# Adding weighted expert rows to the residual in DRAM with an accumulating scatter

**Trace summary.** The page is one execution under the profiler, slowest core; times in us unless marked ns, Lnnn a source line. Parts: engine busy times, 40 slices in busy tenths (PEclk is TensorE's granted clock), DMA queues, the critical chain, the costliest instruction groups (busy, mean ns, idle before and its releaser), DMA issues.

```text
span 331.5 us, 7042 instructions
## 1 busy us (share of the span) xinstructions
PE 266.4 (80%) x2054; PEld 231.7 (70%) x2055; DVE 188.9 (57%) x598; ACT 123.8 (37%) x357; POOL 114.7 (35%) x149
## 2 busy tenths in 40 slices
PE   2869999999999999997623399999999999993000
PEld 1657677878786878775413399999999999993000
DVE  1323344857586767644457676666666666651790
ACT  2224537474755565554100043333333333330152
POOL 8000001202030302111400426767676777743251
PEclk9995767997999797958655589999999999999555
DMA  6740545454555453640014001111111111221921
GB/s 166 197 65 2 95 114 93 117 95 129 96 164 80 136 93 131 127 145 0 16 23 123 20 21 49 44 51 43 47 47 47 47 47 47 47 40 33 246 79 47
DMA packets 46155, 26.60 MB, mean 80 GB/s; under 512 B 20359, under 2 KB 40663, under 8 KB 46135
## 3 DMA queue, kind: packets, MB, share of 16 engines
q1 hardware_dynamic: 43638, 21.25, 26.6%
q0 software_dynamic: 2496, 5.12, 5.7%
HBM read 18.55 MB, written 7.80 MB: 79 GB/s over the span
## 4 chain that ended last, share of the span: by engine, by line
PE 67%; DVE 12%; issue 7%; DMA 7%; ACT 2%; POOL 1%; SPq 1%; ACTq 0%; POOLq 0%; DVEq 0%
PE bank L589 22%; PE bank L598 10%; PE bank L403 8%; PE bank L413 4%; PE bank L385 4%; PE bank L386 3%; DVE x_all L1160 2%; DMA qk_t<-qk_dram 2%; PE bank L425 2%; PE bank L391 1%; PE bank L583 1%; DMA qk_dram<-qk_sb 1%; PE bank L365 1%; PE bank L468 1%; PE bank L436 1%
## 5 line engine op out<-in xcount | busy, mean ns | idle before, releaser
L1257 POOL DMA_INDIRECT y_dram<-y_sb,to_row x39 | 38.4, 985 | 29.4 <-DVE y_sb L1136 29.4
L1252 POOL DMA_INDIRECT xg<-x_dram,from_row x39 | 38.2, 980 | 28.9 <-DVE from_row L1067 17.3
L1130 DVE TENSOR_TENSOR inner<-gated,bank 128x512 f32<-128x512 f32 x39 | 26.8, 687 | 35.6 <-PE bank L589 35.6
L755 ACT ACTIVATE gated<-bank 128x512 f32<-128x512 f32 x39 | 23.3, 597 | 60.1 <-PE bank L589 60.1
L598 PE MATMUL bank<-w_sb,inner 128*128 x312 | 41.3, 275 | 0.6 <-DVE y_sb L1136 0.6
L403 PE MATMUL bank<-qk_t,q_t 16*128 16x128 f32 x256 | 40.0, 299 | 2.0 <-DVE q_t L811 1.8
L589 PE MATMUL bank<-xg_t,above 128*128 128x128 f32 x320 | 40.7, 282 | 0.4 <-ACT xg_t L749 0.4
L403 PEld LDWEIGHTS bank<-qk_t,q_t 16*128 16x128 f32 x256 | 33.5, 200 | 8.6 <-issue 6.8
L589 PEld LDWEIGHTS bank<-xg_t,above 128*128 128x128 f32 x320 | 38.9, 199 | 0.7 <-DVE tied L1082 0.7
L659 ACT ACTIVATE e_sb<-bank,least_score 128x128 f32<-128x128 f32 x128 | 36.1, 376 | 6.9 <-DVE least_score L817 6.8
L598 PEld LDWEIGHTS bank<-w_sb,inner 128*128 128x128 f32 x312 | 37.9, 192 | 0.8 <-issue 0.8
(11 more groups left out here) (173 smaller groups left out, 408.4 us busy)
## 6 DMA issues: line engine op xcount, KB each, us to landing
qk_dram<-qk_sb SPq DMA_DIRECT2D x8, 256.0 KB, 2.1
qk_t<-qk_dram SPq DMA_DIRECT2D x16, 128.0 KB, 3.7
w_sb<-in_L_ffn_w1s SPq DMA_DIRECT2D x8, 256.0 KB, 2.9
w_sb<-in_L_ffn_w3s SPq DMA_DIRECT2D x8, 256.0 KB, 3.0
w_sb<-in_L_ffn_w2s SPq DMA_DIRECT2D x8, 256.0 KB, 3.9
w_sb<-y_dram SPq DMA_DIRECT2D x8, 256.0 KB, 4.8
xs<-in_x SPq DMA_DIRECT2D x8, 128.0 KB, 3.4
v_dram<-v_sb SPq DMA_DIRECT2D x8, 128.0 KB, 2.0
```

The source lines that it names most:

```text
L755: act.activation(gated[slot][:, :], HID1[slot][:, :], ACT.Silu).then_inc(gated_made, 1)
L1130: dve.tensor_tensor(inner[slot][:, :], gated[slot][:, :], HID3[slot][:, :], ALU.mult).then_inc(inner_made, 1)
L1252: pool.indirect_dma_start(out=xg[at][:, :], out_offset=None, in_=x2_dram.rearrange("b t e -> (b t) e"), in_offset=bass.IndirectOffsetOnAxi ...
L1257: pool.indirect_dma_start(out=y_dram, out_offset=bass.IndirectOffsetOnAxis(ap=to_row[:, s:s + 1], axis=0), in_=y_sb[s % 2][:, :], in_offse ...
```

**Starting point.**

| what | value |
|---|---|
| time, median of three (lowest, highest) | 335.77 us (330.62, 335.89) |
| the profiled execution, its time and its span | 333.27 us, 331.5 us |
| share of the span busy: PE, PEld, DVE, ACT, POOL | 80%, 70%, 57%, 37%, 35% |
| stretch 185 to 290 us (slots): PE busy, DVE busy, POOL busy, granted clock | 99.98, 67.01, 69.80 us, 0.96 |
| stretch 310 to 331 us (tail): PE busy, DVE busy | 0.00, 12.87 us |
| last scatter starts; first row of the tail on DVE; last ScalarE row | 302.63; 308.93; 325.01 us |
| in the tail: two batch-norm statistics, two aggregations, one root on POOL, two final activations | 0.48, 0.24, 0.69, 0.88 us |
| routing's last list on DVE (`from_row`) starts; first gather starts | 185.47; 185.96 us |

**Computes.**

```python
x = layernorm(x + attention(x))              # 8 heads of 16, rope
x = layernorm(x + cross_attention(ctx, x))
# mixture of experts: x is 2048 rows of 128, 8 experts, inner width 512
probs = softmax(x @ gate_w)
rw, sel = top_k(probs, 2)
rw = rw / rw.sum(-1, keepdims=True)          # two shares for each row
comb = (one_hot(sel, 8) * rw[..., None]).sum(1)
out = zeros_like(x)
for e in range(8):
    out += comb[:, e:e+1] * ((silu(x @ w1s[e]) * (x @ w3s[e])) @ w2s[e])
x = layernorm(x + out)
```

**Modification.** VectorE multiplies each slot's result by a share for each row on its way out of PSUM, and GpSimd scatters it with addition onto `sum_dram`, which holds a second copy of x2. The shares are computed before the slots, stored as two extra columns of `x2_dram`, and come with the gathered rows; two small VectorE operations for each slot pick the one that applies. A row of `sum_dram` gets additions from two slots, and all padding goes to one block of 128 spare rows, so each scatter now waits until the one before it has landed. The tail loads `sum_dram` once, with 16 consecutive rows in a partition, in quarters, and normalises it. The roots are taken by quarters.

```diff
-        y_dram = nc.dram_tensor("y_dram", (Y_ROWS, E), F32, kind="Internal").ap()
-        x2_dram = nc.dram_tensor("x2_dram", (B, S, E), F32, kind="Internal").ap()
+        x2_dram = nc.dram_tensor("x2_dram", (B, S, XW), F32, kind="Internal").ap()
+        sum_dram = nc.dram_tensor("sum_dram", (ROWS + 128, E), F32, kind="Internal").ap()
...
-                sp.dma_start(x2_dram[bass.ds(2 * u, 2)].rearrange("b t e -> t b e"), x2[slot][:, :, :]).then_inc(x2_stored[slot], 16)
+                sp.dma_start(x2_dram[bass.ds(2 * u, 2)].rearrange("b t e -> t b e")[:, :, 0:E], x2[slot][:, :, :]).then_inc(x2_stored[slot], 16)
+                sp.dma_start(sum_dram[bass.ds(256 * u, 256), :].rearrange("(b t) e -> t b e", b=2), x2[slot][:, :, :]).then_inc(x2_stored[slot], 16)
...
+            def store_shares(part, step):
+                rows = (slice(0, B - 2), slice(B - 2, B))[part]
+                sp.wait_ge(share_step, step)
+                sp.dma_start(x2_dram[rows].rearrange("b t e -> t b e")[:, :, E:E + 2], shares[:, rows, :]).then_inc(shares_in, 16)
...
+            sp.wait_ge(scattered, 16 * SLOTS)
+            rows_of = "(p i) e -> p i e"
             for q in range(QUARTERS):
...
+                sp.dma_start(sums[:, cols, :], sum_dram[0:ROWS, :].rearrange(rows_of, i=B)[:, cols, :]).then_inc(rows_in[q], 16)
...
+            def share_of(s, at, k):
+                dve.wait_ge(gathered[at], 16 * k + 16)
+                dve.tensor_tensor(part_share[at][:, :], xg[at][:, E + 1:E + 2], is_choice[:, 1, bass.ds(s, 1)], ALU.mult).then_inc(part_made, 1)
+                wait_alone(dve, part_made, s + 1)
+                dve.scalar_tensor_tensor(out=slot_share[at][:, :], in0=xg[at][:, E:E + 1], scalar=is_choice[:, 0, bass.ds(s, 1)], in1=part_share[at][:, :],
+                                         op0=ALU.mult, op1=ALU.add).then_inc(slot_share_made, 1)
...
-                dve.tensor_copy(y_sb[slot][:, :], Y_SLOT).then_inc(yslot_sb, 1)
...
+                dve.wait_ge(slot_share_made, s + 1)
+                if age >= 2:
+                    dve.wait_ge(scattered, 16 * (s - 1))
+                dve.tensor_scalar(y_sb[at % 2][:, :], Y_SLOT, slot_share[at][:, :], None, ALU.mult).then_inc(yslot_sb, 1)
...
-            dve.wait_ge(x2_back, 16)
-            for u in range(PAIRS + 1):
...
-                    weigh(u, 0)
...
+            for q in range(QUARTERS):
+                cols = slice(q * B // QUARTERS, (q + 1) * B // QUARTERS)
+                dve.wait_ge(rows_in[q], 16)
+                for i in range(cols.start, cols.stop):
+                    dve.bn_stats(stats3[:, i, :], sums[:, i, :]).then_inc(stats3_made, 1)
+                for i in range(cols.start, cols.stop):
+                    dve.wait_ge(stats3_made, i + 1)
+                    dve.bn_aggr(mv3[:, i, :], stats3[:, i, :]).then_inc(mv3_made, 1)
...
             def scatter(s):
                 pool.wait_ge(yslot_sb, s + 1)
-                pool.indirect_dma_start(out=y_dram, out_offset=bass.IndirectOffsetOnAxis(ap=to_row[:, s:s + 1], axis=0),
-                                        in_=y_sb[s % 2][:, :], in_offset=None).then_inc(scattered[s % 2], 16)
+                if s >= 1:
+                    pool.wait_ge(scattered, 16 * s)
+                pool.indirect_dma_start(out=sum_dram, out_offset=bass.IndirectOffsetOnAxis(ap=to_row[:, s:s + 1], axis=0),
+                                        in_=y_sb[s % 2][:, :], in_offset=None, compute_op=ALU.add).then_inc(scattered, 16)
...
-            with pool.Fori(0, PAIRS) as u:
...
+            for q in range(QUARTERS):
```

More of the change, by code:

```diff
@@ L29 @@
 EXPERT_TILES = ROWS // 128
-Y_ROWS = 2 * ROWS + SLOTS * 128
+XW = E + 2
 RING = 4
@@ L36 @@
 COLUMNS = {"cos": TL, "sin": TL, "ident": 128, "before": 128, "same_before": 128, "same": NE, "lower": NE * NE,
-           "tile_rows": EXPERT_TILES, "iota": 128, "token": B, "spare": SLOTS}
+           "tile_rows": EXPERT_TILES, "iota": 128, "token": B, "spare": 1}
 CONST_COLS = sum(COLUMNS.values())
@@ L54, in shape_constants @@
         "token": 128 * np.arange(B)[None, :] + row + 1,
-        "spare": 2 * ROWS + 1 + 128 * np.arange(SLOTS)[None, :] + row,
+        "spare": ROWS + 1 + row,
     }
@@ L97, in build @@
         mask16 = sb("mask16", [128, 2, L], BF16)
-        exponent = sb("exponent", [128, 2])
+        exponent = sb("exponent", [128, B // QUARTERS])
         w_nat = sb("w_nat", [128, 5, 128])
@@ L140, in build @@
         ones = sb("ones", [128, 128])
-        l_top, l_less, prob, p_sum = sb("l_top", [128, B]), sb("l_less", [128, B, NE]), sb("prob", [128, B, NE]), sb("p_sum", [128, B])
+        top, gap, second_exp, exp_sum = sb("top", [128, B, NE]), sb("gap", [128, B]), sb("second_exp", [128, B]), sb("exp_sum", [128, B])
+        shares = sb("shares", [128, B, 2])
         above, tied, rank = sb("above", [128, B, NE, NE]), sb("tied", [128, B, NE, NE]), sb("rank", [128, B, NE])
@@ L148, in build @@
         past, expert_f, expert_of = sb("past", [128, SLOTS, NE]), sb("expert_f", [128, SLOTS]), sb("expert_of", [128, SLOTS], I32)
-        place, product = sb("place", [128, B, NE]), [sb(f"product{n}", [128, B, NE]) for n in range(4)]
+        place, product = sb("place", [128, B, NE]), [sb(f"product{n}", [128, B, NE]) for n in range(2)]
         dest, dest_i = sb("dest", [128, 2, B]), sb("dest_i", [128, 2, B], I32)
@@ L152, in build @@
         dest_tile, dest_row = sb("dest_tile", [128, 2, B], F16), sb("dest_row", [128, 2, B], F16)
-        share, share_sum = sb("share", [128, 2, B]), sb("share_sum", [128, B])
         counting, token16 = sb("counting", [128, 128, B], F16), sb("token16", [128, B], F16)
@@ L156, in build @@
         tile_is = sb("tile_is", [128, 2, SLOTS, B], F16)
-        taken, is_second, is_empty = sb("taken", [128, 2, SLOTS]), sb("is_second", [128, SLOTS]), sb("is_empty", [128, SLOTS])
-        number, number_in, number_out = sb("number", [128, SLOTS]), sb("number_in", [128, SLOTS]), sb("number_out", [128, SLOTS])
+        taken, is_choice, is_empty = sb("taken", [128, 2, SLOTS]), sb("is_choice", [128, 2, SLOTS]), sb("is_empty", [128, SLOTS])
+        number = sb("number", [128, SLOTS])
         from_row, to_row = sb("from_row", [128, SLOTS], U32), sb("to_row", [128, SLOTS], U32)
@@ L162, in build @@
         w2_sb = sb("w2_sb", [128, NE, C, 128])
-        xg = ring(sb, "xg", [128, 128])
+        xg = ring(sb, "xg", [128, XW])
+        part_share, slot_share = ring(sb, "part_share", [128, 1]), ring(sb, "slot_share", [128, 1])
         xg_t = two(sb, "xg_t", [128, 128])
@@ L168, in build @@
         y_sb = two(sb, "y_sb", [128, 128])
[L171 to L174, removed]
+        sums = x_all[:, :, :]
+        out_rows = w3_sb[:, 0:NE // 2, :].rearrange("h e i -> h (e i)").rearrange("p (i e) -> p i e", i=B)
+        stats3, mv3 = sb("stats3", [128, B, 6]), sb("mv3", [128, B, 2])
+        var3, rstd3, less3, shift3 = [sb(name, [128, B]) for name in ("var3", "rstd3", "less3", "shift3")]
         bank = [ctx.enter_context(nc.psum_tensor(f"bank{n}", [128, 512], F32)) for n in range(8)]
@@ L213, in build @@
         x2_stored = two(sem, "x2_stored")
-        route_step, route_exp, total_ps, totals_sb, place_ps = sem("route_step"), sem("route_exp"), sem("total_ps"), sem("totals_sb"), sem("place_ps")
+        route_step, total_ps, totals_sb, place_ps = sem("route_step"), sem("total_ps"), sem("totals_sb"), sem("place_ps")
         hot_made, table_ps, lists_made, ones_set = sem("hot_made"), sem("table_ps"), sem("lists_made"), sem("ones_set")
@@ L219, in build @@
         experts_in = sem("experts_in")
-        gathered, scattered = ring(sem, "gathered"), two(sem, "scattered")
+        gathered, scattered = ring(sem, "gathered"), sem("scattered")
         xgt_ps, xgt_sb, hid1_ps, hid3_ps, gated_made, inner_made = (
@@ L223, in build @@
         w_set, yslot_ps, yslot_sb = sem("w_set"), sem("yslot_ps"), sem("yslot_sb")
-        x2_back, rows_in = sem("x2_back"), [sem(f"rows_in{q}") for q in range(QUARTERS)]
-        weighed, res3_made, stats3_made, mv3_made, var3_made, rstd3_made, shift3_made, out_made, out_stored = [
-            sem(name) for name in ("weighed", "res3_made", "stats3_made", "mv3_made", "var3_made", "rstd3_made", "shift3_made", "out_made", "out_stored")]
+        rows_in = [sem(f"rows_in{q}") for q in range(QUARTERS)]
+        spare_set, top_made, share_step, share_exp, shares_in, part_made, slot_share_made = [
+            sem(name) for name in ("spare_set", "top_made", "share_step", "share_exp", "shares_in", "part_made", "slot_share_made")]
+        stats3_made, mv3_made, var3_made, rstd3_made, shift3_made, out_made, out_stored = [
+            sem(name) for name in ("stats3_made", "mv3_made", "var3_made", "rstd3_made", "shift3_made", "out_made", "out_stored")]
         def compared(logits_of):
@@ L316, in _ @@
             store_x2(6, 0)
+            sp.dma_start(sum_dram[ROWS:ROWS + 128, :], x[0]).then_inc(spare_set, 16)
```

(164 more changed lines are left out.)

**Effect.** New time over old: 1.151, so slower.

The changed kernel takes 382.62 us (median of four, 382.08 to 383.97) against 334.4 us for the kernel before (median of four, 330.62 to 335.89): a ratio of 1.151, 95% interval 1.145 to 1.158. It is 48 us slower, far outside the range forecast. One execution of the kernel before, of 336.65 us beside the last experiment, fell in a slower state and is left out of its comparison. The profiled executions have spans of 382.1 and 331.5 us, 50.6 us apart.

A forecast was written before the change was run, and what follows sets the result against it. It took the ordered scatters' 3.08 us cycle to replace TensorE's 2.79 us as the slots' bound. The sum was 335.8 - 7.3 (tail) + 11.0 (cycle) + 1.3 (last scatters) = 340.8 us; predicted 341 us, range 327 to 360.

The forecast's parts named there:

- The mechanism: Slots: each scatter waits for the one before to land; the 3.08 us cycle becomes the bound, 0.29 us more per slot.
- Its first term: Scatters in the slots: an adding scatter, reading and writing DRAM, was estimated to land in 2.8 us.
- Its second term: Scatters in the slots: from release to start on GpSimd pass 0.28 us.
- 11 + 1.3 us forecast for the slots: The 38 slots: 11 us lost to the longer cycle, 1.3 more because the last scatters no longer close up.
- hide behind TensorE: Slots before the change: TensorE is the bound at 2.79 us a slot; GpSimd, VectorE and the scatters hide behind it.
- keep its pace: Slots: if an addition lands in 2.5 us or less, the loop loses nothing and the time is about 329 us.
- The way to a slower kernel: Slots: an addition landing in 3.2 us makes the cycle 3.48, costing 26 us; 356 us; slower by over 2% had 0.43.
- The tail: After the last scatter: 17.0 us falls to 10.4, a gain of 6.6, and one load for two gives perhaps 0.7.
- about even: Before the slots: shares leave the slots' start, two maxima and a difference enter the routing's chain; no net change.
- small gaps: TensorE in the slots: gaps from the longer cycle were taken as too small to cost its clock.

The follow-up runs named there:

- the last experiment: GpSimd's two waits ahead of a scatter put in the other order (landing first, then VectorE's result), against the changed kernel: 361.33 us, ratio 1.085 to the kernel before.

**Why the prediction was wrong.**

- **The main cause.** Each scatter with addition had to wait until the one before had landed, and that round trip took 4.19 us: 3.4 to land and 0.75 to 0.8 to start the next. It replaced TensorE's 2.79 us as the bound of the 38 steps and added 55.0 us to the span. With the addition left out and the order kept the kernel took 343.7 us, with the addition kept and the order gone (each scatter to places of its own) 344.6 us, with neither 330.5 us, and with both 382.6 us. So the two together cost 52 us, where one by one they cost 13 and 14: the time of a step is the longest of several cycles, not their sum. With the addition alone a step takes GpSimd's own 3.18 us, with the order alone 3.17 us; only where the longer landing and the longer start both stand in one cycle does it reach 4.19.

- **The mechanism was named; two of its terms were too small.** The prediction had the cycle as landing plus start, 2.8 + 0.28 = 3.08 us, with TensorE no longer the bound, and 11 us for it. Its first term, the landing of an addition, was estimated from a gather (2.6 us) at 2.8; it measured 3.4. The missing 0.6 us are 0.6 x 38 = 23 us of the time. An addition lands 1.1 us later than a plain scatter (2.24 us), and its instruction on GpSimd is 0.6 us longer (1.59 us against 0.98), which no row of a gather could show, since a gather takes 0.99 there. Whether the 0.6 is part of the 1.1 was not tried.

- **The start after a landing was the other.** Its second term, 0.28 us from release to start, was read where a scatter had one wait. The change gave it two, one for VectorE's result and one for the landing, and the one that comes last, the landing, stood as an instruction of its own: 0.75 us. That is 0.47 x 38 = 18 us. With only the order of GpSimd's two waits turned round the pause fell to 0.27 us and the kernel took 361.3 us. The two missed terms make 41 of the 43 us between the 11 + 1.3 us forecast for the slots and the 55.0 measured.

- **GpSimd was taken to hide behind TensorE.** With the addition it no longer does even without any wait for a landing: 3.18 us against 2.79. The prediction never added up GpSimd's own cycle with a longer instruction, and so held that with an addition landing in 2.5 us or less the loop would keep its pace and the kernel take 329 us. With no wait for a landing at all the adding kernel took 344.6 us, so however early an addition lands, 329 was not there; and with plain scatters in order, which land in 2.24 us, it was 343.7.

- **The way to a slower kernel** that the prediction named, a longer landing, was the right one, but too small: it had 3.2 us and a kernel of 356 us, with the same 0.28 for the start.

- **The tail came out well.** Forecast were 10.4 us from the first VectorE row to the last activation and 7.3 us gained in all; it took 9.1 us (368.66 to 377.80), and from the last scatter to the end 8.9 us went, although that scatter lands 1.1 us later. With plain scatters, free of each other, it was 10.1 us.

- **Called about even, the start was not.** The prediction set the work on shares that leaves the start of the slots against two maxima and a difference that enter the routing, and had no term for the second store of every pair. The first scatter came 4.5 us later, and 2.9 to 3.6 us later in the traces of the four kernels made from it, which all have the change's new work before the slots. Of the 4.5, 3.7 were there by the last root of the second normalisation (167.93 before, 171.61 after). Which part of the new work does it, the second store of every pair or the maxima on VectorE, was not tried, and how much is TensorE's clock stays open: from 150 to 165 us it was granted 0.50 in the changed kernel and 0.73 in the one before. With the two waits turned round it was 0.73 too; there the last root came only 1.7 us later (169.64), and the first scatter still 3.4 (201.6).

- **TensorE's small gaps cost little clock in the slots.** The prediction took them to cost none. From 205 to 300 us the clock was granted 0.96 with 76.6 us busy of 95, against 1.00 and 95.0 before. It fell twice, to 0.66 on average from 265 to 270 us and to 0.72 from 280 to 285. The seven steps there took 4.03 to 4.30 us, like the rest, so the clock explains none of the 1.4 us a step: TensorE is not on the cycle.

- **The landing as an estimate.** The Trainium skill, "DMA: Bandwidth & Descriptors", section on the anatomy of one DMA (gpsimd path), gives about 2.0 us plus bytes over 436 GB/s for one transfer, which for the 64 KB of a scatter would be 2.15 us, an estimate from that page. By that, the plain scatters of this case (2.24 us) agree. The additions (3.2 to 3.4 us) do not, by over 1 us. The same section of the Trainium skill says that the fixed part is mostly "completion latency, not setup latency"; here 1.0 of the 2.24 us of a plain scatter and 1.6 of the 3.4 us of an adding one are GpSimd's instruction, so in both the larger part comes after it. The same page of the Trainium skill, in its rules for kernel authors, asks that an accumulating DMA wait for an earlier one on the same bytes. No run here left that wait out where rows are shared, so its need was not tried; its price is the round trip above.

**What to carry to other kernels.**

When a change makes operations wait for one another, write the whole cycle down: GpSimd's own time, the landing, and the pause from landing to next start, each from a row with the same kind of operation and the same number of waits, and compare the sum with the bound of today. In this kernel an adding scatter of 128 rows of 512 bytes costs 1.6 us of GpSimd and lands after 3.4, so in a chain it needs about 3.6 us of other work a step to hide behind, and 4.2 if the late wait is the one that stands alone. Where an instruction has two waits, look in the trace which one is separate, and write the one that is satisfied last so that it is not that one: here, first.

**What the runs showed that was not expected.**

- An indirect DMA with addition takes 1.59 us on GpSimd, a plain one 0.98 to 1.00, with the same rows, bytes and addresses. Over the kernel its queue has 6,864 packets where the plain form has 2,496; if gathers and scatters share the 2,496 equally (32 each), an addition has 144.
- The wait that stands as an instruction of its own delays the DMA behind it by 0.48 us more (0.75 against 0.27) when it is the last to be satisfied. Turning GpSimd's two waits round, with nothing left out, was worth 21 us of 382.6.
- Two causes in one cycle did not add: the addition cost 14 us alone and the order 13 us, and together they cost 52 us.
